# A graph layer's opening: weights of keys and values loaded early, edge pairs from the third tile on

### What does this kernel compute?

```python
xn = _layernorm(x)
agg = segment_sum(xn[src], dst)                 # the edges
g = relu((xn + agg) @ W1 + b1) @ W2 + b2
q = xn @ Wq.T;  k, v = split(xn @ Wkv.T)        # 8 heads of 64
Q, K = elu(q) + 1, elu(k) + 1
KV = einsum('nshd,nshv->nhdv', K, v / N)
att = einsum('nlhd,nhdv,nlh->nlhv', Q, KV, 1 / (Q . K.sum)) * N
x = x + g + att
x = x + ffn(layernorm(x))                       # shared expert, top 2 of 8 routed experts
```

### What was edited?

W_K and W_V are loaded right behind the first two tiles of x, each on its own semaphore; W_K is split in two halves, and the first key product starts on the first half. The edge lists come after the weights; x comes as tiles 0-1, 2-4, 5-9. The root of the variance is made by POOL with a power of -0.5 in place of ScalarE's square root and VectorE's reciprocal. POOL also makes the edge columns. VectorE does statistics first, then bounds, the halves of W_K, ranges, and the tables later. TensorE begins with 22 products of ones and three more behind the bounds. Both value products and the first state step come ahead of all edge pairs, which begin with tile 2.

```diff
-            return range(5 * t // 2, 5 * (t + 1) // 2)
+            return range(PAIRS_BY[t], PAIRS_BY[t + 1])   # PAIRS_BY = [0, 0, 0, 2, 5, 8, 11, 14, 17, 21, PAIRS]
# loads (SyncE)
             sp.dma_start(dst2[:, :, :], d["dst_rows"]).then_inc(rows_in, 16)
+            sp.dma_start(stage[:, 0, :], d["weights"][0]).then_inc(wk_in, 16)
+            sp.dma_start(stage[:, 1, :], d["weights"][1]).then_inc(wv_in, 16)
             sp.dma_start(dsti[:, :], d["dst_cols"]).then_inc(edge_in, 16)
             sp.dma_start(srci[:, :], d["src_cols"]).then_inc(edge_in, 16)
-            sp.dma_start(stage[:, 0, :], d["weights"][0]).then_inc(stage_in, 16)
...
-            sp.wait_ge(stage_in, 16)
-            sp.dma_start(stage[:, 1, :], d["weights"][1]).then_inc(stage_in, 16)
# POOL, behind its constants
+            def roots(n, lo, hi):
+                pool.wait_ge(var_ok, n + 1)
+                pool.tensor_tensor(r1[:, 2, lo:hi], r1[:, 0, lo:hi], r1[:, 1, lo:hi], ALU.pow).then_inc(root_ok, 1)
+            pool.memset(r1[:, 1, :], -0.5).then_inc(part_ok, 1)
+            roots(0, 0, 2)
+            roots(1, 2, 5)
...   # seven operations: src_in and key from srcf and dstf
+            roots(2, 5, T)
# ScalarE
-            roots(0, 0, 2)
             normal(0)
-            split_hi(*first_units[0])
+            first_hi()
+            node_columns(0)
             normal(1)
-            node_columns(0)
+            split_hi(*first_units[1])
             node_columns(1)
-            roots(1, 2, T)
+            keys(0)
+            edge_numbers()
             normal(2)
-            split_hi(*first_units[1])
-            keys(0)
-            adjacency(0)
             keys(1)
-            adjacency(1)
+            normal(3)
             values(0)
-            for t in range(1, T):
+            values(1)
+            node_columns(2)
+            for t in range(2, T):
# VectorE
+            dve.wait_ge(x0_in, 32)
+            link(spreads(0, 2))
+            scales(0, 0, 2)
+            bounds()
             low(0)
-            edge_columns()
+            first_lo(0)
+            first_lo(1)
+            ranges()
+            low(1)
+            split_lo(*first_units[1])
+            dve.wait_ge(xa_in, 32)
+            link(spreads(2, 5))
+            scales(1, 2, 5)
             tables()
-            split_lo(*first_units[0])
-            low(1)
-            edges(0)
-            dve.wait_ge(xa_in, 32)
-            spreads(2, 6)
-            edges(1)
+            keys(0)
+            low(2)
             dve.wait_ge(xb_in, 32)
-            link(spreads(6, T))
-            variances(2, T)
-            scales(1, 2, T)
-            split_lo(*first_units[1])
-            low(2)
-            for t in range(1, T):
+            link(spreads(5, T))
+            scales(2, 5, T)
+            keys(1)
+            low(3)
+            dve.wait_ge(cols_ok, 2)
+            for t in range(2, T):
# TensorE
+            warm(22)
+            chunk_rows()
+            warm(3)
             node_columns(0)
             keys(0)
+            tile_ranges()
             node_columns(1)
             keys(1)
+            values(0)
+            values(1)
+            state(0)
+            node_columns(2)
             pe.wait_ge(tab_ok, 1)
-            edges(0)
-            edges(1)
-            values(0)
-            for t in range(1, T):
+            for t in range(2, T):
```

More of the change, by code:

```diff
@@ L235, in gps_layer @@
         rows_in, edge_in, small_in, stage_in = sem("rows_in"), sem("edge_in"), sem("small_in"), sem("stage_in")
+        wk_in, wv_in, wk_hi, wk_lo = sem("wk_in"), sem("wv_in"), sem("wk_hi"), sem("wk_lo")
         b2_in, hid_out, acc_out, pad_out = sem("b2_in"), sem("hid_out"), sem("acc_out"), sem("pad_out")
@@ L246, in gps_layer @@
             sem("ln_bn"), sem("ln_mv"), sem("ln_ve"), sem("ln_sd"), sem("ln_r"), sem("z_ok"))
-        var_ok, root_ok, scale_ok, z1_ok = sem("var_ok"), sem("root_ok"), sem("scale_ok"), sem("z1_ok")
+        var_ok, root_ok, scale_ok, z1_ok, exp_ok, part_ok, cols_ok = (
+            sem("var_ok"), sem("root_ok"), sem("scale_ok"), sem("z1_ok"), sem("exp_ok"), sem("part_ok"), sem("cols_ok"))
         xn_hi, xn_lo = sem("xn_hi"), sem("xn_lo")
@@ L289, in gps_layer @@
         Q_END = {4: 1, 5: 3, 6: 5, 7: 7, 8: 8, 9: 10}
+        PAIRS_BY = [0, 0, 0, 2, 5, 8, 11, 14, 17, 21, PAIRS]
         def pairs_of(t):
-            return range(5 * t // 2, 5 * (t + 1) // 2)
+            return range(PAIRS_BY[t], PAIRS_BY[t + 1])
         first_units = [(U_WK, SLOT_WK), (U_WV, SLOT_WV), (U_WQ, SLOT_WQ), (U_W1, SLOT_W1), (U_W2, SLOT_W2)]
@@ L307, in _ @@
             sp.dma_start(dst2[:, :, :], d["dst_rows"]).then_inc(rows_in, 16)
+            sp.dma_start(stage[:, 0, :], d["weights"][0]).then_inc(wk_in, 16)
+            sp.dma_start(stage[:, 1, :], d["weights"][1]).then_inc(wv_in, 16)
             sp.dma_start(dsti[:, :], d["dst_cols"]).then_inc(edge_in, 16)
             sp.dma_start(srci[:, :], d["src_cols"]).then_inc(edge_in, 16)
-            sp.dma_start(stage[:, 0, :], d["weights"][0]).then_inc(stage_in, 16)
[L311 to L314, removed]
-            sp.wait_ge(stage_in, 16)
-            sp.dma_start(stage[:, 1, :], d["weights"][1]).then_inc(stage_in, 16)
+            sp.dma_start(x_sb[0:112, 2:5, :], xv[0:112, 2:5]).then_inc(xa_in, 16)
+            sp.dma_start(x_sb[112:P, 2:5, :], xv[112:P, 2:5]).then_inc(xa_in, 16)
+            sp.dma_start(x_sb[0:112, 5:T, :], xv[0:112, 5:T]).then_inc(xb_in, 16)
+            sp.dma_start(x_sb[112:P, 5:T, :], xv[112:P, 5:T]).then_inc(xb_in, 16)
             sp.dma_start(b1[:, :], d["b1"]).then_inc(small_in, 16)
@@ L323, in _ @@
             sp.dma_start(bias_in[EXPERTS:EXPERTS + 1, :], d["shared_b"]).then_inc(small_in, 16)
-            with sp.Fori(2, N_UNITS) as u:
-                sp.wait_ge(stage_in, 16 * u)
+            sp.wait_ge(w_lo, 1)
+            sp.dma_start(stage[:, 0, :], d["weights"][2]).then_inc(stage_in, 16)
+            with sp.Fori(3, N_UNITS) as u:
+                sp.wait_ge(stage_in, 16 * u - 32)
                 sp.sem_inc(passed, 1)
@@ L354, in _ @@
             pool.iota(node_id[:, :], [[P, T]], base=0, channel_multiplier=1, **exact).then_inc(const_ok, 1)
+            def roots(n, lo, hi):
+                pool.wait_ge(var_ok, n + 1)
+                pool.tensor_tensor(r1[:, 2, lo:hi], r1[:, 0, lo:hi], r1[:, 1, lo:hi], ALU.pow).then_inc(root_ok, 1)
+            pool.memset(r1[:, 1, :], -0.5).then_inc(part_ok, 1)
+            pool.wait_ge(part_ok, 1)
+            roots(0, 0, 2)
+            roots(1, 2, 5)
+            at = slice(LEAD, LEAD + CHUNKS)
+            pool.wait_ge(edges_f, 2)
+            pool.tensor_scalar(whole[:, 0, :], srcf[:, :], 1.0 / P, 0.5 / P - 0.5, ALU.mult, ALU.add).then_inc(part_ok, 1)
+            pool.wait_ge(part_ok, 2)
+            pool.tensor_scalar(whole[:, 1, :], whole[:, 0, :], ROUND, None, ALU.add).then_inc(part_ok, 1)
+            pool.wait_ge(part_ok, 3)
+            pool.tensor_scalar(whole[:, 0, :], whole[:, 1, :], -ROUND, None, ALU.add).then_inc(part_ok, 1)
+            pool.wait_ge(part_ok, 4)
+            pool.tensor_scalar(whole[:, 1, :], whole[:, 0, :], float(-P), None, ALU.mult).then_inc(part_ok, 1)
+            pool.wait_ge(part_ok, 5)
+            pool.tensor_tensor(src_in[:, at], whole[:, 1, :], srcf[:, :], ALU.add).then_inc(cols_ok, 1)
+            pool.tensor_scalar(dstf[:, :], dstf[:, :], float(T), None, ALU.mult).then_inc(part_ok, 1)
+            pool.wait_ge(part_ok, 6)
+            pool.tensor_tensor(key[:, at], dstf[:, :], whole[:, 0, :], ALU.add).then_inc(cols_ok, 1)
+            roots(2, 5, T)
             for t in range(T):
@@ L458, in split_hi, with first_hi, edge_numbers @@
                 half = u % 2 if half is None else half
-                act.wait_ge(stage_in, 16 * (u + 1))
+                if isinstance(u, int) and u == U_WV:
+                    act.wait_ge(wv_in, 16)
+                else:
+                    act.wait_ge(stage_in, 16 * u - 16)
                 act.activation(wslots[:, slot, 0, :], stage[:, half, :], ACT.Copy, scale=S_W).then_inc(w_hi, 1)
[L462 to L473, removed]
+            def first_hi():
+                act.wait_ge(wk_in, 16)
+                for n, done in enumerate((wk_hi, w_hi)):
+                    part = slice(n * UNIT // 2, (n + 1) * UNIT // 2)
+                    act.activation(wslots[:, SLOT_WK, 0, part], stage[:, 0, part], ACT.Copy, scale=S_W).then_inc(done, 1)
+            def edge_numbers():
+                act.wait_ge(edge_in, 32)
+                act.activation(dstf[:, :], dsti[:, :], ACT.Copy).then_inc(edges_f, 1)
+                act.activation(srcf[:, :], srci[:, :], ACT.Copy).then_inc(edges_f, 1)
             def normal(t):
                 b = t % 2
+                if t in (0, 2, 5):
+                    act.wait_ge(scale_ok, (0, 2, 5).index(t) + 1)
                 if t >= 2:
@@ L529, in adjacency @@
                                ACT.Copy).then_inc(adj_out, 1)
```

(120 more changed lines are left out.)

### Where does the old version spend its time?

How to read it: one execution, slowest core, us unless ns; L and a number is a source line. 1 busy time by engine, 2 the same in 40 slices (tenths; PEclk the granted TensorE clock), 3 DMA queues, 4 the chain that set the end, 5 groups by cost and what they waited for, 6 DMA issues and landing times.

```text
span 739.4 us, 12214 instructions
## 1 busy us (share of the span) xinstructions
PE 682.3 (92%) x3930; PEld 412.1 (56%) x3931; DVE 310.0 (42%) x695; ACT 297.0 (40%) x433; POOL 177.9 (24%) x206
## 2 busy tenths in 40 slices
PE   0599999998999899999999799999999899999993
PEld 0377676675555566666665345556555445555551
DVE  6798647446655445334313695212113342111110
ACT  4386565420556455455443424321004453222220
POOL 2000000049000011111111212223002656454441
PEclk9999999999999999999999999999999999999998
DMA  9221000001534122010010332115112996666653
GB/s 237 89 64 52 1 2 1 1 15 47 182 114 171 57 85 86 31 52 30 28 55 29 114 113 82 41 51 185 56 42 81 268 272 158 129 128 129 128 101 41
DMA packets 17741, 65.55 MB, mean 89 GB/s; under 512 B 2345, under 2 KB 2685, under 8 KB 13737
## 3 DMA queue, kind: packets, MB, share of 16 engines
q1 hardware_dynamic: 6911, 35.38, 14.5%
q0 software_dynamic: 7776, 21.24, 13.4%
q10 hardware_dynamic: 3018, 8.46, 3.4%
HBM read 49.79 MB, written 15.28 MB: 88 GB/s over the span
## 4 chain that ended last, share of the span: by engine, by line
PE 57%; issue 18%; DVE 11%; POOL 5%; DMA 4%; ACT 4%; DVEq 0%; POOLq 0%; SPq 0%; ACTq 0%
PE ps L1301 44%; PE ps L1386 4%; PE ps L1441 3%; DVE wslots L769 3%; PE ps L1581 3%; POOL he L382 2%; DMA got<-hid,gcur 2%; ACT wslots L460 2%; POOL x_sb L368 1%; PE ps L1326 1%; DMA hid<-he 1%; PE ps L1597 1%; POOL out L427 1%; DVE st L806 1%; DVE h_s L1221 1%
## 5 line engine op out<-in xcount | busy, mean ns | idle before, releaser
L1301 PE MATMUL ps<-wslots,heT 128*128 x648 | 144.9, 380 | 0.7 <-ACT heT L721 0.5
L1301 PE MATMUL ps<-fT,wslots 128*128 128x417 f16 (+1 forms) x576 | 104.7, 343 | 5.7 <-DVE h_s L1221 5.7
L1301 PE MATMUL ps<-wslots,fT 128*125 128x512 f16 x480 | 108.6, 384 | 0.5 <-DVE fT L1059 0.3
L1301 PEld LDWEIGHTS ps<-wslots,heT 128*128 128x128 f16 x648 | 63.1, 98 | 71.5 <-issue 2.1
L769 DVE SCALAR_TENSOR_TENSOR wslots<-stage,wslots 128x2048 f16<-128x2048 f32 (+1 forms) x31 | 72.0, 2332 | 58.1 <-ACT wslots L460 58.0
L1301 PEld LDWEIGHTS ps<-fT,wslots 128*128 128x128 f16 x576 | 55.9, 98 | 53.4 <-DVE h_s L1221 7.8
L1301 PEld LDWEIGHTS ps<-wslots,fT 128*125 (+1 forms) x480 | 65.2, 138 | 36.6 <-issue 1.4
L1301 PE MATMUL ps<-wslots,xnT 128*125 128x512 f16 x240 | 59.3, 399 | 13.1 <-DVE wslots L769 12.0
L382 POOL TENSOR_TENSOR he<-h,he 125x512 f16<-125x512 f32 x20 | 23.1, 1155 | 180.2 <-ACT he L632 180.2
L460 ACT ACTIVATE wslots<-stage 128x2048 f16<-128x2048 f32 (+1 forms) x31 | 58.6, 1904 | 17.4 <-DMA stage<-weights 14.9
L427 POOL DMA_INDIRECT out<-y,scur x27 | 46.8, 1732 | 58.4 <-ACT y L739 35.2
(11 more groups left out here) (235 smaller groups left out, 870.0 us busy)
## 6 DMA issues: line engine op xcount, KB each, us to landing
stage<-weights SPq DMA_DIRECT2D x31, 1024.0 KB, 4.9
hid<-he ACTq DMA_DIRECT2D x10, 500.0 KB
out<-acc ACTq DMA_DIRECT2D x10, 250.0 KB
x_sb<-x SPq DMA_DIRECT2D x2, 896.0 KB
out<-pad ACTq DMA_DIRECT2D x2, 256.0 KB, 2.2
x_sb<-x SPq DMA_DIRECT2D x1, 448.0 KB
got<-hid,gcur POOLq DMA_INDIRECT x27, 5.0
out<-y,scur POOLq DMA_INDIRECT x27, 4.9
```

Of the source, the lines that this page charges most:

```text
L1301: ins = pe.matmul(out_ap, left(lh, k), right(rh, k), start=start and k + lh + rh == 0, stop=stop and k == blocks - 1 and lh == 1)
```

### What were the times without the change?

| | us |
|---|---|
| median of three runs | 746.09 (744.95 to 747.46) |
| profiled execution: time | 741.12 |
| profiled execution: span | 739.4 |
| TensorE (PE) busy | 682.3 (92%) |
| VectorE (DVE) busy | 310.0 (42%) |
| ScalarE (ACT) busy | 297.0 (40%) |
| GpSimd (POOL) busy | 177.9 (24%) |

### What did the forecast say?

The prediction took VectorE's chain to bound the opening up to about 37 us and TensorE to set the pace from there. Some 6 us less work plus 1.5 us from a sooner start gave 7.5, so 738.5 us, range 733.5 to 743.5.

### Faster or slower?

The edit saved 0.66% of the run time.

| | before | after |
|---|---|---|
| median of 11 runs each, us | 745.96 (744.52 to 747.46) | 741.11 (737.99 to 744.02) |
| ratio, with its 95% interval | | 0.9934 (0.9914 to 0.9953) |
| profiled execution: time, us | 741.12 | 739.32 |
| profiled execution: span, us | 739.4 | 737.6 |
| TensorE busy, us | 682.3 | 691.5 |

The kernel became 4.9 us faster by the medians (745.96 - 741.11). The profiled execution of the kernel before, 741.12 us, is faster than all of its 11 timed runs, so the two traces lie closer together than the medians. TensorE is busy 9.2 us longer; 7.8 us of that are the 25 products of ones.

The account below looks back on a forecast made before the run.

Parts of the forecast that it names:

- The forecast's first step: Opening up to about 37 us: a VectorE chain binds it, with TensorE working only 3.58 us of 27.1 to 37.3.
- The step on the work left: TensorE's unbroken stretch: two value products, a state step and transposes leave, two pairs enter; some 6 us less.
- a term that the forecast counted as removed: Start of TensorE's stretch: the first value product, 4.33 us at the slow clock, counted as moved ahead of the stretch.
- The step on the start: Start of TensorE's stretch, now with the first edge pair: estimated at 36 us, 1 to 2 us sooner.
- The feared way to slower: Opening: POOL's slow pow and edge columns hold the first pair until about 46 us; 750 us; slower has chance 0.05.
- The step on the products of ones: TensorE's start: warming brings the first key product to 2.80 us, but it ends before VectorE is done; nothing counted.
- The sum: Whole kernel: 6 us less work in the stretch plus 1.5 us from its sooner start, 7.5 us, so 738.5 us.
- come through whole: Behind TensorE's unbroken stretch: nothing is changed there, so the full 7.5 us gain should reach the kernel's time.

### Why the kernel got faster, and why by less than forecast

**The main cause.** The low half of W_V now comes on VectorE ahead of the statistics of tiles 2 to 9 and of all edge pairs, so both value products and the first state step fill time in which TensorE would wait for VectorE's first pair. TensorE's unbroken stretch, in which it works without a pause up to the end of the opening, starts where it did (37.50 us, before 37.31) but is 3.5 us shorter (110.52 us, before 114.01). With that one instruction put back behind the statistics, and everything else of the change kept, the kernel took 747.26 us, ratio to the kernel before 1.0021 (0.999 to 1.0051) instead of 0.9934, and the opening ended at 153.56 us instead of 148.02; TensorE then waited 12.75 us for the low half. It depends on what stands ahead of it: in the kernel before, with the split alone moved forward on both engines and the loads in their old order, ScalarE waited 5.63 us for W_V and the ratio was 1.0053 (1.0022 to 1.0083); with the high half further back on ScalarE, behind a copy that waits for TensorE's first key product, VectorE stood still for 7.71 us and the ratio was 1.0107 (1.0081 to 1.0133). Split and load together, with the pairs in their old place, were not run.

**The forecast's first step held: VectorE, not TensorE, bounds the opening up to 37 us.** With the statistics of five tiles moved behind two pairs, TensorE's first pair started at 34.23 us in place of 37.50. But the opening then ended only 1.0 us sooner, as the third pair waited 3.03 us and it and the product behind it then ran slow (2.31 and 3.43 us): the bound reaches as far as the third pair. What the forecast did not see is that in the kernel before this chain ran through ScalarE too: VectorE stood still for 3.34 us ahead of the low half of W_V, for ScalarE's high half.

**The step on the work left held for the work and missed a term of the clock.** The forecast took about 6 us out of the stretch: two value products, a state step and transposes moved ahead, two pairs moved in. From the start of the stretch to the end of the opening it was 114.01 us before (37.31 to 151.32) and is 110.52 now (37.50 to 148.02): 3.5 us less. What is missing is the size of a term that the forecast counted as removed and that came back, 2.6 us: it took the first value product of before at its slow 4.33 us (granted clock 0.63 from 37.31 to 41.50), as if the slow clock left with it. After the gaps ahead of the first pair TensorE is again mostly at the slow level (granted clock 0.58 from 37.50 to 43.90), so the pair and the third key product take 2.31 and 4.36 us instead of 1.28 and 2.78. With TensorE kept busy through those gaps they took 1.28 and 2.78, at a granted clock of 1.00, and the rest of the opening was 107.91 us, 2.6 less; but in that trace an earlier product ran slow and the pair came 2 us later, and the kernel as a whole took 740.75 us, ratio 0.9934 (0.991 to 0.9957), as without those products. So the term is shown in the trace, and that its removal would bring time is not. The Trainium skill (TensorE: Matmul & The Clock Gate, Part 1) says that the array idles at 1.2 GHz and that activity releases it to 2.4; the two runs agree, 0.58 behind gaps and 1.00 behind work. Not every gap does it: the second value product of the kernel after, behind a wait of 3.69 us, took 2.80 us, as at full clock.

**The step on the start failed.** The forecast put the first pair at 36 us, 1.5 sooner than the old start, because VectorE hands two pairs and the edge columns away and the roots lose their round trip to ScalarE. It starts at 37.50, 0.2 later than the old start. The round trip was replaced by one to POOL that is longer: VectorE waited 3.2 us in three waits for POOL's power, and before 0.3 us for ScalarE's root. That took back most of the 3.34 us for which VectorE no longer waits ahead of the low half of W_V. Nor did its work shrink: it was busy for 26.85 us up to the old start and for 27.35 up to the new one. Two key sums, two low halves of rows (0.7 us each), the first pair and a third group of the small operations behind the statistics (about 1 us, which the forecast did not count) stand where two pairs and the edge columns stood. That the waits lie in the chain that leads to the pair is read from the trace; a kernel with the roots back on ScalarE was not run. The feared way to slower, POOL so slow that the first pair comes at about 46 us, came only in part: there were these 3.2 us, but the edge columns were done at 26.3 us, and VectorE first needs them at 34.6.

**The step on the products of ones held in what it counted.** The forecast counted nothing for them. Its 2.80 us for the first key product was not reached in the trace of the kernel after (4.17), though it was with the low half of W_V put back and with TensorE kept busy ahead of the first pair. Without all 25 that product took 5.09 us, and the first pair still started at 37.56; the kernel took 740.63 us, ratio 0.9938 (0.9912 to 0.9964).

**The sum.** Forecast 1.5 + 6 = 7.5 us; the opening shows -0.2 + 3.5 = 3.3 us. The forecast said that this would come through whole. In the traces the first transposes of gathered rows start at 563.57 us before and 560.81 after, so 2.8 of it are there; the spans end 1.8 us apart, as the section behind took 175.8 and 176.8 us in the two executions. The medians differ by 4.9 us, with an interval of 3.5 to 6.4 (745.96 times what the bounds of the ratio leave to 1). What the medians have beyond 3.3 us is not explained. The profiled execution before (741.12 us) was faster than all 11 timed runs of its kernel (744.52 to 747.46), so the two traces show less than the typical difference; the scatter of that last section may be the reason, but the other timed runs have no trace that would show it. So the medians' 4.9 us are nearer to the forecast's 7.5 than the 3.3 us seen in the opening, and as far as the traces show that part of the agreement is luck.

### What carries over to other kernels?

When one engine's queue feeds all others in an opening, ask of each of its instructions which work elsewhere it releases, and put those first that release the most: here one instruction of 2.3 us decided over the whole gain, but moved alone, without the early load, it brought nothing. Moving the work out of a slow stretch of TensorE behind a wait need not remove the slowness; here it fell on what came first behind a later wait. Before handing a small operation to a free engine, count the round trip and not only the work: here 0.93 to 1.30 us for each power on POOL.

### What did the runs show of the hardware that was not expected?

POOL's power on 125 partitions by 2, 3 and 5 elements took 0.74, 0.87 and 1.19 us, and VectorE waited 0.93, 0.98 and 1.30 us for it.

The length of the last wait alone does not tell the clock behind it: behind a wait of 3.69 us the second value product took 2.80 us in the kernel after (granted clock 1.00), behind one of 4.38 us it took 5.38 with TensorE kept busy ahead of the first pair (0.50), whose instructions up to there are the same, and behind one of only 2.70 us it took 4.44 without the products of ones (0.61).

The profile's granted clock does not show every slow product: it reads 1.00 during the first key product of the kernel before, which took 4.84 us, and of the kernel without the products of ones, which took 5.09, while the second key product before, at 1.00 too, took 2.80.

The section from the first transposes of gathered rows to the end took 175.3 to 180.8 us in eight traces, with no change to its code: 176.8 in the kernel after, 175.3 with the statistics of five tiles moved behind two pairs, 180.8 with TensorE kept busy ahead of the first pair, although the three entered it within 0.5 us of each other (560.81, 560.58 and 560.37 us).
